# Decoder with state-space block, two attention layers and experts, one core: input in four loads, the first block's chain in chunks and halves, its rows stacked, and the experts' choice in quarters

## The chip, the core and the metric

The kernel runs on 1 core of a Trainium2 chip. Its engines have queues of their own: TensorE (PE in the profile; PEld is its weight load), VectorE (DVE), ScalarE (ACT), GpSimd (POOL), and SyncE (SP), which issues all DMAs here. The metric is the device time of one execution in microseconds, as a median over runs.

## The reference

T = 32 x 56 = 1792 tokens with 256 features pass six blocks; each is x = layernorm(x + block(x)): a state-space block, cross attention, a ternary feed-forward, self attention, cross attention, experts. The change touches the first and the last.

```python
# block 1
x = layer_norm(feat, ln_w, ln_b) @ in_proj_W.T             # 256 -> 96
x = silu(conv1d(x, conv_w, padding=1) + conv_b)            # 3 taps per channel, along 56 steps
dbc = x @ x_proj_W.T                                       # 96 -> 6 + 16 + 16
delta = softplus(dbc[..., :6] @ dt_proj_W.T + dt_proj_b) * 0.001
# per channel d (96) and state n (16), along the 56 steps:
#   h = exp(delta * A[d, n]) * h + delta * B[n] * x[d];  y[d] = sum_n h * C[n];  y += x * D
out = y @ out_proj_W.T + feat
# block 6
scores = sigmoid(x @ router_w)                             # 32 experts in 8 groups of 4
# each group's two best summed; 4 groups kept; 8 experts kept; weights normalised, times 2.5
routed = sum_e weight_e * (silu(x @ w_gate[e]) * (x @ w_up[e])) @ w_down[e]
out = routed + shared(x)                                   # 256 wide, laid out as 2 more experts
```

## The kernel before

It is written in one engine program each; semaphores are counted, and an engine runs its instructions in the written order. Tokens are laid out as 16 tiles of 112 (`TILE`), or 4 chunks of 448 columns (`CHUNK`).

**First block.** SyncE loads the input as one transfer (L398), then constants and weights. VectorE takes the statistics of 16 tiles (L591), ScalarE the root (L961), then tile by tile VectorE normalises (`xn`, L585, two buffers), TensorE transposes (L1505) and ScalarE writes `x_feat`. When all tiles are through, TensorE projects the four chunks to 96 channels (L1518), ScalarE copies them to `m_pad`, and VectorE convolves all 1792 columns in three instructions (L599 to L603). SiLU gives `m_u`; x-projection (L1524) and delta-projection (L1529) follow; `m_ud`, which is u times D, goes into the output's banks by an identity (L1533). Softplus is made on VectorE and ScalarE in halves of 896 columns: `m_t1`, `m_t2` (L615 to L618), exp, log and exp on ScalarE (L996 to L1002), a polynomial on VectorE (L626 to L637). It gives `m_delta` and `m_du`. Both are split into a leading part (fp32r) on ScalarE and a remainder on GpSimd (first half, L1308, L1311) or VectorE (second half, L643, L646).

**Scans.** 96 channels x 16 states are 1536 rows, 12 steps of 128. In step i TensorE spreads the rows of delta and du over 128 partitions (`spread_rows`, L1559, L1560: leading part and remainder for each, four matmuls a chunk, in bank pairs 4/5 and 6/7 that alternate by chunk). ScalarE reads a pair: exp into `m_da`, a copy into `m_dr`, two buffers each. GpSimd multiplies `m_dr` by `m_bb` into `m_dbu` (L1317), VectorE scans (L654) into one of four buffers `m_h` and multiplies it by `m_cc` (L657). After three steps TensorE sums their states into the output's banks (`add_states`, L1569); it is issued behind `spread_rows(4)`, `(7)`, `(10)` and at the end. The scan of step i from 4 on waits for `m_ymm`, the sum that frees its buffer: scan 4, 7 and 10 for the first, second and third.

**Last block.** TensorE makes the router's products of all 16 tiles into one bank (L1946). ScalarE takes the exponential, VectorE chooses for all tokens at once (L878 to L917), TensorE turns the weights, SyncE writes them to DRAM (`route_rows`) and reads back one row for each expert and chunk over 128 partitions (`e_tw`). GpSimd makes `e_xlo`, the remainder of the tokens, then those of the first weights. For each chunk 34 experts follow (`NEX`; 32 routed, then 2 shared with weight 1): TensorE `gate_up` (12 matmuls, L1961) and `down` (6, L1972) of fp32r in three products, VectorE `e_up` (L926), `e_h` (L930), `e_hlo` (L932), ScalarE SiLU, `e_hhi` and the weights' leading parts, GpSimd their remainders (L1469, L1474). TensorE stands two experts ahead with `gate_up`.

Of the kernel before, what the change touches and what calls it, by code (L numbers as in the profile page):

```python
# [19 lines left out]
T = NSEQ * S  # L20
# [12 lines left out]
MQ = MG // MR  # L33
H = 16
# [21 lines left out]
class Signal:  # L56
# [32 lines left out]
def build(nc, a, out, stages=6):  # L89
# [10 lines left out]
    def sig(name, credit=0):  # L100
# [23 lines left out]
    ln_rstd = sb("ln_rstd", [TILE, NT])  # L124
    phase_base = cursor[0]
# [14 lines left out]
    pad_base = cursor[0]  # L140
# [8 lines left out]
    m_ud = sb("m_ud", [DI, T])  # L149
# [7 lines left out]
    m_rep = sb("m_rep", [DI, MG, 128], F32R)  # L157
# [147 lines left out]
    rw_dram = nc.dram_tensor("route_rows", (NEX, T), F32, kind="Internal").ap()  # L305
# [3 lines left out]
    x_ld = sig("x_ld")  # L309
# [77 lines left out]
    def _(sp):  # L387
# [118 lines left out]
        sp.dma_start(r_wt[NE:NEX, :], a["c_ones"]).then_inc(w_ld[5].sem, 16)  # L506
# [11 lines left out]
        def load_routing(c, e, j):  # L518
            sp.wait_ge(e_upr.sem, e_upr.at(NEX * c + e - 1))
            sp.dma_start(e_tw[:, j, :], rw_dram[e, bass.ds(CHUNK * c, CHUNK)].partition_broadcast(128)  # L520
                         ).then_inc(e_tld[j].sem, 16)

        def load_chunk(c, last):

            with sp.Fori(0, NEX // 2 - 1) as i:
                for j in range(2):
                    e = 2 * i + j
                    load_routing(c, e, j)
                    load_gate_up(NEX * c + e + 2, e + 2, j)
# [23 lines left out]
    def _(dve):  # L553
# [11 lines left out]
        def norm(k):  # L565
# [16 lines left out]
            for t in range(NT):  # L582
                if k == 0 and t >= 2:
# [14 lines left out]
        dve.wait_ge(m_ev.sem, m_ev.at(NCH))  # L598
        v.tensor_scalar(m_c[:], m_pad[:, :, 0:S], m_cw[:, 0:1], m_cb[:, 0:1], ALU.mult, ALU.add).then_inc(ch.sem, ch.one())  # L599
        dve.wait_ge(ch.sem, ch.all())  # L600
        v.scalar_tensor_tensor(m_c[:], m_pad[:, :, 1:1 + S], m_cw[:, 1:2], m_c[:], ALU.mult, ALU.add).then_inc(ch.sem, ch.one())
        dve.wait_ge(ch.sem, ch.all())
        v.scalar_tensor_tensor(m_c[:], m_pad[:, :, 2:2 + S], m_cw[:, 2:3], m_c[:], ALU.mult, ALU.add  # L603
                               ).then_inc(m_convd.sem, 1)
        dve.wait_ge(m_exp.sem, m_exp.at(1))
        v.tensor_scalar(m_a[:], m_a[:], -1.0, None, ALU.mult).then_inc(ch.sem, ch.one())
        dve.wait_ge(m_silu.sem, m_silu.at(1))
        v.tensor_scalar(m_ud[:], m_u[:], m_dp[:, 0:1], None, ALU.mult).then_inc(m_silu.sem, 1)

        dve.wait_ge(m_mm.sem, m_mm.at(3 * NCH))  # L610
        half = lambda t, h: t[:, 2 * CHUNK * h:2 * CHUNK * h + 2 * CHUNK]
        for h in range(2):
            zt = ps[0:DI, 4 + 2 * h:6 + 2 * h, 0:CHUNK]
            v2 = lambda t: half(t, h).rearrange("p (c n) -> p c n", c=2)
# [332 lines left out]
        with dve.Fori(0, NCH - 1) as c:  # L947
            chunk(c, False)
# [1145 lines left out]
```

## Time and profile before

| | us |
|---|---|
| median of 3 runs (2730.57 to 2738.12) | 2734.81 |
| profiled execution | 2737.15 |
| its span, first to last instruction | 2735.4 |
| first scan starts, last scan starts | 105.71, 210.22 |
| first residual of block 1 | 223.29 |
| router's first product, first down product | 2138.02, 2196.89 |

The profile comes from one execution. A timeline row has the start, the busy time and the instruction, with xN where equal ones in a row are merged; in brackets stands the idle time of the engine before it and who ended it. Idle time of an engine that nobody waits for costs nothing. The granted TensorE clock, on average 0.923 of 2.4 GHz, is 1.00 or 0.50 in most stretches.

### The profile page before, as it was taken

How to read it: one execution, taken by the hardware profiler on the slowest of the kernel's cores; microseconds unless marked ns; L12 is line 12 of the kernel's file. 1: busy time of each engine (PE TensorE's matmuls, PEld its weight loads, DVE VectorE, ACT ScalarE, POOL GpSimd, SP SyncE). 2: the span in 40 equal slices, each digit the busy share in tenths (PEclk: the TensorE clock that was granted, in tenths of full speed). 3: DMA queues.
4: the chain of work that ended last, by engine and by line, in shares of the span. 5: the costliest groups of instructions: out<-in, count | busy, mean ns of one | idle time of the engine just before them, and what ended most of it. 6: DMA issues, size and time to landing. Idle time of an engine off the chain costs nothing. (4 is left out here: it accounts for less than half of the span.)

```text
span 2735.4 us, 48855 instructions
## 1 busy us (share of the span) xinstructions
PE 2458.7 (90%) x15001; PEld 1649.2 (60%) x15001; DVE 1633.8 (60%) x2577; ACT 1197.6 (44%) x2353; POOL 1439.9 (53%) x1231
## 2 busy tenths in 40 slices
PE   5667999699999999999999989888788589999997
PEld 2444666355555555555555745677666478888896
DVE  4896777556556565566555232566455556666655
ACT  3442222345555455554554021333333266666654
POOL 0461555466666666676665100355356156665664
PEclk8566999799999999999999999899689599999998
DMA  1000110000000000000000200000000055555564
GB/s 46 0 0 14 31 30 20 29 16 18 19 21 23 18 18 21 24 18 18 21 23 11 74 0 0 3 0 0 1 0 0 13 163 166 153 160 157 158 167 133
DMA packets 97663, 122.36 MB, mean 45 GB/s; under 512 B 18481, under 2 KB 75405, under 8 KB 97614
## 3 DMA queue, kind: packets, MB, share of 16 engines
q1 hardware_dynamic: 97614, 121.71, 15.8%
q8 instruction: 30, 0.49, 0.1%
q14 instruction: 19, 0.16, 0.0%
HBM read 112.12 MB, written 2.08 MB: 42 GB/s over the span
## 5 line engine op out<-in xcount | busy, mean ns | idle before, releaser
L1094 ACT ACTIVATE b_pt<-ps 125x448 f32<-125x448 f32 x768 | 393.9, 547 | 406.9 <-PE ps L1687 386.6
L1370 POOL TENSOR_TENSOR b_sum<-b_pt 125x448 f32<-125x448 f32 x384 | 432.2, 1146 | 216.0 <-PE ps L1712 196.5
L731 DVE TENSOR_REDUCE b_mx<-ps 128x1 f32<-128x500 f32 x672 | 402.1, 670 | 160.7 <-PE ps L1671 160.7
L1703 PE MATMUL ps<-b_pt,b_kvr 125*64 125x448 f32 x1536 | 331.0, 551 | 12.5 <-ACT q_ctx L956 12.5
L1685 PE MATMUL ps<-q_all,b_khi 128*125 (+1 forms) x768 | 300.8, 392 | 3.5 <-DMA b_q<-b_mrow 2.4
L1469 POOL TENSOR_TENSOR e_gulo<-e_wgu,e_guhi 128x512 fp32r<-128x512 f32 x136 | 192.0, 1412 | 171.8 <-ACT e_guhi L956 170.1
L1687 PE MATMUL ps<-b_q,b_klo 128*125 128x448 f32 x768 | 281.3, 366 | 0.0
L1671 PE MATMUL ps<-b_khi,b_q 96*128 96x500 f32 x672 | 255.0, 430 | 5.5 <-DVE b_khi L726 5.5
L1961 PE MATMUL ps<-e_xhi,e_guhi 128*128 (+1 forms) x544 | 201.4, 370 | 10.4 <-issue 10.4
L723 DVE TENSOR_TENSOR b_klo<-ps,b_khi 64x375 fp32r<-64x375 f32 x128 | 69.9, 546 | 235.0 <-ACT b_khi L956 233.0
L1961 PE MATMUL ps<-e_xhi,e_gulo 128*128 (+1 forms) x544 | 200.9, 369 | 0.0
L1961 PE MATMUL ps<-e_xlo,e_guhi 128*128 (+1 forms) x544 | 200.5, 369 | 0.0
L1703 PEld LDWEIGHTS ps<-b_pt,b_kvr 125*64 125x64 f32 x1536 | 95.8, 136 | 162.2 <-issue 120.6
L1427 POOL TENSOR_TENSOR n_km<-n_kf,n_hm 128x448 f32<-128x448 f32 x128 | 115.8, 936 | 145.5 <-ACT n_kf L956 145.5
L932 DVE TENSOR_TENSOR e_hlo<-e_h,e_hhi 128x448 fp32r<-128x448 f32 x136 | 128.0, 941 | 87.7 <-ACT e_hhi L956 87.7
L1685 PEld LDWEIGHTS ps<-q_all,b_khi 128*125 128x125 f32 x768 | 143.5, 187 | 53.2 <-issue 23.7
L1474 POOL TENSOR_TENSOR e_dlo<-e_wd,e_dhi 128x256 fp32r<-128x256 f32 x136 | 145.3, 1068 | 51.8 <-ACT e_dhi L956 51.8
L1671 PEld LDWEIGHTS ps<-b_khi,b_q 96*128 96x128 f32 x672 | 120.8, 191 | 84.4 <-issue 39.2
L699 DVE TENSOR_TENSOR a_prod<-ps,a_rope 96x448 f32<-96x448 f32 x256 | 141.7, 613 | 33.8 <-PE ps L1618 26.1
L1687 PEld LDWEIGHTS ps<-b_q,b_klo 128*125 128x125 f32 x768 | 144.4, 188 | 18.8
L1328 POOL TENSOR_TENSOR a_rot<-a_prod 96x448 f32<-96x448 f32 x64 | 73.6, 1150 | 150.4 <-PE ps L1627 97.4
L930 DVE TENSOR_TENSOR e_h<-e_up,e_act 128x448 f32<-128x448 f32 x136 | 112.3, 826 | 64.7 <-ACT e_act L1247 57.0
(265 smaller groups left out, 4903.8 us busy)
## 6 DMA issues: line engine op xcount, KB each, us to landing
e_wgu<-in_W_exp SPq DMA_DIRECT2D x136, 256.0 KB, 2.8
e_tw<-route_rows SPq DMA_DIRECT2D x136, 224.0 KB, 3.4
e_wd<-in_W_exp SPq DMA_DIRECT2D x136, 128.0 KB, 2.5
b_kv<-in_ctx SPq DMA_DIRECT2D x32, 375.0 KB
b_rrep<-b_rec SPq DMA_DIRECT2D x256, 28.0 KB, 1.8
a_wq<-in_Wq SPq DMA_DIRECT2D x16, 128.0 KB, 2.1
a_wo<-in_Wo_T SPq DMA_DIRECT2D x16, 128.0 KB, 2.1
x_tok<-in_x SPq DMA_DIRECT2D x1, 1792.0 KB, 9.3
```

The costliest lines, as they stand in the source:

```text
L699: ins = v.tensor_tensor(a_prod[:, q, k, :].rearrange("p (b s) -> p b s", s=S), ps[0:HALFQ, 2 * q + half, 0:CHUNK].rearrange("p (b s) -> p ...
L731: v.tensor_reduce(b_mx3[:, j, k // 3, k % 3:k % 3 + 1], ps[:, k % 3, 0:4 * KP], AX.X, ALU.max).then_inc(b_mxd.sem, 1)
L932: v.tensor_tensor(e_hlo[:, j, :], e_h[:, j, :], e_hhi[:, j, :].bitcast(F32), ALU.subtract).then_inc(e_hl.sem, 1)
L1094: nc.scalar.activation(b_pt[:, c % 4, CHUNK * g:CHUNK * g + CHUNK], ps[0:KP, 3 + (2 * c + g) % 3, 0:CHUNK], ACT.Exp).then_inc(b_exp.sem, 1)
L1370: ins = p.tensor_tensor(b_sum[:, half], b_pt[:, 2 * u % 4, half], b_pt[:, 2 * u % 4 + 1, half], ALU.add)
L1469: p.tensor_tensor(e_gulo[:, j, :], e_wgu[:, j, :], e_guhi[:, j, :].bitcast(F32), ALU.subtract).then_inc(e_gul.sem, 1)
L1474: p.tensor_tensor(e_dlo[:, j, :], e_wd[:, j, :], e_dhi[:, j, :].bitcast(F32), ALU.subtract).then_inc(e_dl.sem, 1)
L1671: mm(ps[:, r, 0:4 * KP], b_q[0:MROW, nj, 128 * i:128 * i + 128], b_khi[0:MROW, nj, 4 * KP * r:4 * KP * r + 4 * KP], start=True, stop=True) ...
L1685: mm(bank, b_khi[:, j, KP * c:KP * c + KP], q_all[:, :, bass.ds(S * b, S)].rearrange("p (i g) s -> p g i s", g=2)[:, g, :, :], start=True, ...
L1687: mm(bank, b_klo[:, j, KP * c:KP * c + KP], b_q[:, j, CHUNK * g:CHUNK * g + CHUNK], start=False, stop=True).then_inc(b_st.sem, 1)
L1703: ins = mm(ps[64 * g:64 * g + 64, 6, 0:CHUNK], b_kvr[:, c, :], b_pt[:, c % 4, CHUNK * g:CHUNK * g + CHUNK], start=c == 0, stop=c == KC - 1 ...
L1961: ins = mm(ps[:, 2 * w + j, 0:CHUNK], m, x, start=n == 0, stop=n == len(parts) - 1)
```

## The change

- The input comes in four loads, one per chunk; the first goes ahead of the three constants, three behind them. Statistics start per load. A square root on a dummy column is put ahead of ScalarE's first wait.
- TensorE projects chunk c as soon as its tiles are through, between the transposes. VectorE copies chunks 0 and 1 to `m_pad`, ScalarE chunks 2 and 3. Convolution, SiLU, x- and delta-projection run in two halves. `m_ud` is gone: a diagonal of D (`m_diag`) is the weight in place of the identity.
- Rows stacked: leading part and remainder stand in one tile of 128 partitions (`m_dla`, `m_dua`: 64 channels; `m_dlb`, `m_dub`: the other 32), so that one matmul sums both; `spread_rows` has two matmuls a chunk. All remainders are VectorE's; those of the last 32 channels come behind the first scan.
- `m_dr` is gone: VectorE multiplies from PSUM into `m_dbu` (`drive`), for the next step, between scan and product. The product with `m_cc` is shared: columns 0 to 1119 (`POOL_COLS`) GpSimd, the rest VectorE (`weigh`).
- Last block: the shared experts come first in each chunk, with weights of 1 from a constant; the choice is made per chunk. That of chunk 0 stands ahead of the experts; those of chunks 1 to 3 are cut into 20 parts, each behind one expert of the chunk before. The first weights are loaded, led and subtracted ahead of the last normalisation. The router's products go to four banks, and `e_xlo` follows by chunk. The loop over chunks is written out.

The core of the diff:

```diff
+        for c in range(NCH):
+            dve.wait_ge(x_ld[c].sem, x_ld[c].at(16))
+            for t in range(TPC * c, TPC * c + TPC):
+                v.bn_stats(ln_stats[:, t, :], x_tok[:, t, :]).then_inc(ln_st.sem, 1)
...
         act.wait_ge(c_ld.sem, c_ld.at(48))
+        nc.scalar.activation(ln_pre[:], ident[0:TILE, 0:1], ACT.Sqrt)
         norm(0)
...
+                if k == 0 and t in (7, 11, 15):
+                    project(t // 4 - 1)
...
+        def drive(i, c):
+
+            cols = slice(CHUNK * c, CHUNK * c + CHUNK)
+            dve.wait_ge(m_rpm.sem, m_rpm.at(NCH * i + c + 1))
+            v.tensor_tensor(m_dbu[:, i % 2, cols], ps[:, 5 + 2 * (c % 2), 0:CHUNK], m_bb[:, cols], ALU.mult).then_inc(m_dbe.sem, 1)
...
             if i >= 4:
                 dve.wait_ge(m_ymm.sem, m_ymm.at((i - 4) // MQ + 1))
...
+        for i in range(MG):
+            scan(i)
+            if i == 0:
+                remainders(0)
+                remainders(1)
+            if i + 1 < MG:
+                drive(i + 1, 0)
+                drive(i + 1, 1)
+            if i + 1 < MG:
+                drive(i + 1, 2)
+                drive(i + 1, 3)
+            weigh(i)
...
                 if NCH * i + c >= 2:
                     pe.wait_ge(m_rpe.sem, m_rpe.at(NCH * i + c - 1))
+                    pe.wait_ge(m_dbe.sem, m_dbe.at(NCH * i + c - 1))
...
         for i in range(MG):
-            pool.wait_ge(m_rpe.sem, m_rpe.at(NCH * (i + 1)))
-            if i >= 2:
-                pool.wait_ge(m_scan.sem, m_scan.at(i - 1))
-            p.tensor_tensor(m_dbu[:, i % 2, :], m_dr[:, i % 2, :], m_bb[:], ALU.mult).then_inc(m_dbu_rdy.sem, 1)
+            h = m_h[:, i % 4, 0:POOL_COLS]
+            pool.wait_ge(m_scan.sem, m_scan.at(i + 1))
+            p.tensor_tensor(h, h, m_cc[:, 0:POOL_COLS], ALU.mult).then_inc(m_hcp.sem, 1)
...
+            if not last:
+                for part in range(ROUTE_PARTS):
+                    expert(NEX * c + 2 + part, part % 2)
+                    choose(c + 1, part)
```

In the order of the instructions this shows as follows. TensorE, first block, from the transposes (`ident,xn`) to the x-projection (`m_u,m_xp`); before:

```order
1 L1505 MATMUL ps<-ident,xn 128x112 x32
2 L1514 MATMUL ps<-ident,m_al 128x12
3 L1518 MATMUL ps<-x_feat,m_in 96x448 x8
4 L1524 MATMUL ps<-m_u,m_xp 38x448 x4
5 L1529 MATMUL ps<-m_dbc,m_dt 96x448 x4
```

and now:

```order
1 L1626 MATMUL ps<-ident,xn 128x112 x16
2 L1612 MATMUL ps<-x_feat,m_in 96x448 x2
3 L1626 MATMUL ps<-ident,xn 128x112 x8
4 L1612 MATMUL ps<-x_feat,m_in 96x448 x2
5 L1626 MATMUL ps<-ident,xn 128x112 x8
6 L1612 MATMUL ps<-x_feat,m_in 96x448 x4
7 L1636 MATMUL ps<-ident,m_al 128x12
8 L1644 MATMUL ps<-m_u,m_xp 38x448 x2
9 L1648 MATMUL ps<-m_dbc,m_dt 96x448 x2
```

Two projections stand among the transposes, and the x-projection comes in two halves with the delta-projection between.

VectorE, scan loop, steps 2 to 4 (`m_h<-m_da,m_dbu` is a scan); before:

```order
51 L654 SCALAR_TENSOR_TENSOR m_h<-m_da,m_dbu 128x1792
52 L657 TENSOR_TENSOR m_h<-m_h,m_cc 128x1792
53 L654 SCALAR_TENSOR_TENSOR m_h<-m_da,m_dbu 128x1792
54 L657 TENSOR_TENSOR m_h<-m_h,m_cc 128x1792
55 L654 SCALAR_TENSOR_TENSOR m_h<-m_da,m_dbu 128x1792
```

and now:

```order
61 L701 SCALAR_TENSOR_TENSOR m_h<-m_da,m_dbu 128x1792
62 L693 TENSOR_TENSOR m_dbu<-ps,m_bb 128x448 x4
63 L708 TENSOR_TENSOR m_h<-m_h,m_cc 128x672
64 L701 SCALAR_TENSOR_TENSOR m_h<-m_da,m_dbu 128x1792
65 L693 TENSOR_TENSOR m_dbu<-ps,m_bb 128x448 x4
66 L708 TENSOR_TENSOR m_h<-m_h,m_cc 128x672
67 L701 SCALAR_TENSOR_TENSOR m_h<-m_da,m_dbu 128x1792
```

Between scan 3 (64) and scan 4 (67) stand the four products of step 4, which free TensorE's banks. TensorE at the same place, the end of `spread_rows(4)` and the first sum of states (`m_h,m_sum`), now:

```order
50 L1684 MATMUL ps<-m_dla,m_rep 128x448
51 L1684 MATMUL ps<-m_dua,m_rep 128x448
52 L1684 MATMUL ps<-m_dla,m_rep 128x448
53 L1684 MATMUL ps<-m_dua,m_rep 128x448
54 L1694 MATMUL ps<-m_h,m_sum 32x448 x12
55 L1684 MATMUL ps<-m_dlb,m_repb 128x448
```

The sum stands behind the same step's rows as before; what those rows wait for has changed, `m_dbe` of `drive` besides `m_rpe`.

## Rows read from the trace of the kernel before

**Rows 1.** The page: busy time, share of the span and instructions of each engine
```profile
PE 2458.7 (90%) x15001; PEld 1649.2 (60%) x15001; DVE 1633.8 (60%) x2577; ACT 1197.6 (44%) x2353; POOL 1439.9 (53%) x1231
```

**Rows 2.** VectorE's timeline from 0 us: start, us, instruction, xcount, [idle before <-releaser]
```profile
12.20 7.82 DVE L591 BATCH_NORM_STATS2 ln_stats<-x_tok  x16 [12.20 <-DMA x_tok<-in_x]
...
22.64 0.25 DVE L580 RECIPROCAL ln_rstd<-ln_std 112x16 f32<-112x16 f32 x1 [1.62 <-ACT ln_std L961]
```

**Rows 3.** ScalarE's timeline of the same stretch, columns as in 2
```profile
21.10 1.28 ACT L961 ACT_TABLE_LOAD   x1 [21.10 <-DVE ln_var L578]
...
64.48 0.95 ACT L996 ACTIVATE m_t<-m_t 96x896 f32<-96x896 f32 x1 [2.29 <-DVE m_t L618]
...
69.85 1.79 ACT L1002 ACTIVATE m_sq<-m_sq 96x896 f32<-96x896 f32 x2
```

**Rows 4.** TensorE's timeline of the same stretch
```profile
23.49 8.98 PE L1505 MATMUL ps<-ident,xn 112*128 112x112 f32 x32 [23.49 <-DVE xn L585]
...
32.60 8.27 PE L1518 MATMUL ps<-x_feat,m_in 128*96 128x448 f32 x16
```

**Rows 5.** The projection's line by itself: ns shortest/median/longest, first and last start
```profile
L1518 PE MATMUL ps<-x_feat,m_in x16: 539/539/1062, 32.6 to 40.3; 128*96 128x448 f32 x16
```

**Rows 6.** Timeline of VectorE, from the convolution to the first scan
```profile
41.48 1.21 DVE L599 TENSOR_SCALAR m_c<-m_pad,m_cw,m_cb 96x1792 f32<-96x1792 f32 x1 [9.52 <-ACT m_pad L956]
...
57.88 1.15 DVE L615 TENSOR_SCALAR m_t<-ps,m_dtb 96x896 f32<-96x896 f32 x1 [8.04 <-PE ps L1529]
...
70.83 1.09 DVE L626 TENSOR_TENSOR m_t<-m_t,m_sq 96x896 f32<-96x896 f32 x1 [4.74 <-ACT m_sq L1002]
...
82.12 2.84 DVE L628 TENSOR_TENSOR m_sq<-m_t 96x896 f32<-96x896 f32 x1
...
105.71 3.89 DVE L654 TENSOR_TENSOR_SCAN m_h<-m_da,m_dbu 128x1792 f32<-128x1792 f32 x1 [8.84 <-POOL m_dbu L1317]
```

**Rows 7.** Timeline of GpSimd, 0 to 155 us
```profile
83.98 2.91 POOL L1311 TENSOR_TENSOR m_dulo<-m_du,m_duhi 96x896 fp32r<-96x896 f32 x1
...
134.25 7.61 POOL L1317 TENSOR_TENSOR m_dbu<-m_dr,m_bb 128x1792 f32<-128x1792 f32 x1 [1.87 <-ACT m_dr L956]
```

**Rows 8.** Timeline of VectorE, scan loop, a middle and the last step
```profile
138.10 5.65 DVE L657 TENSOR_TENSOR m_h<-m_h,m_cc 128x1792 f32<-128x1792 f32 x1
...
210.22 3.88 DVE L654 TENSOR_TENSOR_SCAN m_h<-m_da,m_dbu 128x1792 f32<-128x1792 f32 x1
```

**Rows 9.** Timeline of TensorE, two of the four sums of states
```profile
165.26 3.75 PE L1569 MATMUL ps<-m_h,m_sum 128*32 128x448 f32 x24
...
191.52 5.96 PE L1569 MATMUL ps<-m_h,m_sum 128*32 128x448 f32 x24 [1.32 <-DVE m_h L657]
```

**Rows 10.** The line e_up of the last block by itself (columns as in 5)
```profile
L926 DVE TENSOR_TENSOR e_up<-ps,e_tw x136: 607/624/627, 2194.9 to 2714.6; 128x448 f32<-128x448 f32 x136
```

**Rows 11.** TensorE's timeline, 2095 to 2205 us, router to first expert
```profile
2138.02 12.12 PE L1946 MATMUL ps<-r_w,x_feat 128*112 128x32 f32 x64 [0.79 <-ACT x_feat L956]
...
2160.57 0.71 PE L1961 MATMUL ps<-e_xhi,e_guhi 128*128 128x448 f32 x1 [10.43 <-issue]
...
2180.35 3.17 PE L1993 MATMUL ps<-ident,r_m 112*32 112x112 f32 x16 [11.89 <-DVE r_m L917]
...
2196.89 1.11 PE L1972 MATMUL ps<-e_hhi,e_dhi 128*128 128x448 f32 x2 [13.37 <-ACT e_hhi L956]
```

**Rows 12.** VectorE's timeline, 2110 to 2205 us
```profile
2150.88 1.75 DVE L878 TENSOR_SCALAR r_s<-r_m 112x512 f32<-112x512 f32 x1 [15.91 <-ACT r_m L1270]
...
2194.89 0.62 DVE L926 TENSOR_TENSOR e_up<-ps,e_tw 128x448 f32<-128x448 f32 x1 [14.59 <-DMA e_tw<-route_rows]
```

**Rows 13.** Windows: length, busy us of each engine, granted clock, DMA share, GB/s
```profile
2350.00:2400.00 50.00, 50.00 (x242) 44.28 (x241) 32.20 (x41) 35.29 (x61) 31.98 (x28) 1.00 0.61 164
```

**Rows 14.** Waits from 2200 us on: who waited for whom: us, times, longest
```profile
DVE e_h L930 <- ACT e_act L1247: 57.0, 51, 3.4
...
DVE e_up L926 <- PE ps L1961: 37.9, 57, 2.1
```

More of the change, by code:

```diff
@@ new lines, in keep_choice @@
+        def keep_choice(c):
+            cols = slice(CHUNK * c, CHUNK * c + CHUNK)
+            sp.wait_ge(r_te.sem, r_te.at(c + 1))
+            sp.dma_start(rw_dram[:, cols], r_wt[:, cols]).then_inc(r_st.sem, 16)
+        def load_chunk(c, last):
+            cols = slice(CHUNK * c, CHUNK * c + CHUNK)
+            for e in range(2):
+                load_routing(c, a["c_ones"][e, cols], e, e)
+                load_gate_up(NEX * c + e + 2, e, e)
+                load_down(NEX * c + e + 1, 0 if e else NE + 1, 1 - e)
+            if c == 0:
+                keep_choice(0)
+            sp.wait_ge(r_st.sem, r_st.at(16 * (c + 1)))
+            for lo, hi in ((1, NEX // 2 - 2), (NEX // 2 - 2, NEX // 2 - 1)):
+                with sp.Fori(lo, hi) as i:
+                    for j in range(2):
+                        e = 2 * i + j
+                        load_routing(c, rw_dram[e - 2, cols], e, j)
+                        load_gate_up(NEX * c + e + 2, e, j)
+                        load_down(NEX * c + e + 1, e - 1, 1 - j)
+                if lo == 1 and not last:
+                    keep_choice(c + 1)
@@ L921, in _ @@
+        for part in range(ROUTE_PARTS):
+            choose(0, part)
         dve.wait_ge(xn_rdy.sem, xn_rdy.at(6 * NT))
@@ L937, in chunk @@
             expert(NEX * c + 1, 1)
-            with dve.Fori(1, NEX // 2) as i:
+            if not last:
+                for part in range(ROUTE_PARTS):
+                    expert(NEX * c + 2 + part, part % 2)
+                    choose(c + 1, part)
+            with dve.Fori(1 if last else 1 + ROUTE_PARTS // 2, NEX // 2) as i:
                 for j in range(2):
@@ L946, in _ @@
         expert(0, 0)
-        with dve.Fori(0, NCH - 1) as c:
-            chunk(c, False)
-        chunk(NCH - 1, True)
+        for c in range(NCH):
+            chunk(c, c == NCH - 1)
         norm(6)
@@ L1023, in _ @@
                                      ps[:, bank, 0:CHUNK].rearrange("p (b s) -> p b s", s=S)[:, :, 1:S],
[L1024 to L1025 removed]
+                                     ACT.Exp, scale=m_a[:, g:g + 1]).then_inc(m_rpe.sem, 1)
+            if i == 0:
+                for h in range(2):
+                    copy(half(m_dlb[64:96], h), m_delta[64:DI, NSEQ // 2 * h:NSEQ // 2 * h + NSEQ // 2, :].rearrange("p a b -> p (a b)")
+                         ).then_inc(m_hib.sem, 1)
+                    copy(half(m_dub[64:96], h), half(m_du[64:DI], h)).then_inc(m_hib.sem, 1)
         act.wait_ge(m_ymm.sem, m_ymm.at(MR))
@@ L2005, in chunk @@
                     gate_up(c, 4 * i + e + 2, e % 2)
+            if not last:
+                turn_choice(c + 1)
+            if c == 0:
+                pe.wait_ge(e_xl.sem, e_xl.at(NCH))
             for e in range(NEX - 5, NEX - 1):
@@ L2015, in chunk @@
             turn_outputs(c)
-        pe.wait_ge(r_te.sem, r_te.at(NCH))
-        pe.wait_ge(e_xl.sem, e_xl.at(NCH))
-        with pe.Fori(0, NCH - 1) as c:
-            chunk(c, False)
-        chunk(NCH - 1, True)
+        for c in range(NCH):
+            chunk(c, c == NCH - 1)
         norm(6)
```

446 lines of the change are left out of this document (254 added, 192 removed).

## The prediction, made before the changed kernel had run

> **What bounds the kernel now.** I read the page first: TensorE is busy 90% of the span [rows 1], but the change lies in two places where it isn't the bound, the first block (to 223 us) and the step from the router to the first expert of the last block. So I read the engines' timelines there, then the waits among the experts.
>
> In the first block one chain runs through all engines. VectorE gets the input at 12.20 and needs 7.82 us for its 16 statistics; a table load stands between them and the normalisation [rows 2, 3]. Transposes and projections follow one another [rows 4], then convolution (41.48), softplus (57.88), polynomial (70.83) and, at 105.71, the first of 12 scans [rows 6]. From there the scans start every 9.5 us, up to 210.22 [rows 6, 8]. There VectorE's product takes 5.65 us where 1792 columns at the scale of its shorter rows need 2.0; GpSimd's product lasts 7.61 where it needs 4.0 [rows 7, 8]. Each stands still while the other runs: 3.88 + 2.0 + 4.0 is a step, less 0.4.
>
> In the last block TensorE ends the router's products at 2150.1, waits for GpSimd and for the choice of experts, which VectorE begins at 2150.88, and starts the first down product at 2196.89 [rows 11, 12]. After that TensorE is full [rows 13].
>
> All sums are in the profiled execution (span 2735.4, 2737.15 with what lies around it, 2.3 above the median of 2734.81); differences are taken off the median.
>
> **1. Start to projection.** A quarter of the input should be there by about 6.5 us, the last one no earlier than 12.2, since the same bytes pass the same queue; the last four of 16 statistics (2.0 us) come behind it: 14.2 for 20.0, so 5.8 earlier (4 to 6.3, as three constants go ahead of three of the loads). The root's table load of 1.28 us [rows 3] goes ahead of the wait: 1.3. First transposes at 16.4.
>
> The projections now stand between transposes. A chunk is four instructions; 16 took 8.27 us in all, and they come in two lengths that differ by two, 539 and 1062 ns [rows 4, 5], so a chunk costs 1.5 to 3.0 us, on average 2.1. TensorE runs transposes for 8.98 us because it waits for VectorE at each pair; each projection put between lets VectorE get one pair ahead, which gives 0.5 back. Last projection: 16.4 + 9.0 + 4 x 2.3 - 1.0 = 33.6 (32 to 36), for 40.9: nothing beyond the 7.1 of the start. The gain comes behind it, from halves. The second half's convolution (2.85) ends at 37.0; the first half's SiLU, x-projection and delta-projection (0.95, 3.0, 3.0 at the lower clock) run from 35.4 on, beside it; the second half's softplus ends about 51.3, for 64.46. ScalarE's exp, log, exp with two table loads between (64.48 to 70.8 [rows 3]) stay: the polynomial starts at 57.7 for 70.83, **13.1 earlier** (10 to 17).
>
> **2. Polynomial to first scan.** Before 34.9 us. The first half takes 10.2, then two remainders of 1.1 that GpSimd had taken (3 us each [rows 7]); in exchange VectorE isn't stopped by GpSimd (2.84 for 1.09 in [rows 6], 3.5 in all). Second half with remainders: 12.4. Then four products from PSUM, of which the third and fourth wait for TensorE, 3.3. Total 28.2, **6.7 earlier**; the 4 us product of GpSimd before the first scan is gone.
>
> **3. The 12 scans.** A step is now scan 3.88; four products from PSUM (0.62 each by e_up, the same shape [rows 10]); a product of 672 columns, 0.86. TensorE has two bank pairs, so chunk 3 waits for VectorE's product of chunk 1: two matmuls at 0.37 us a pass and their latency put the four products at 3.2 in place of 2.2. Step: 7.9 (7.35 at the upper clock). GpSimd's 1120 columns are 4.0 x 1120/1792 = 2.5, beside the four products. That e_up never took over 627 ns among GpSimd's subtractions [rows 10] says that an operand from PSUM leaves GpSimd alone. The Trainium skill (SBUF — State Buffer, Who interferes with whom) says the same: two inputs in SBUF contend with a GpSimd that reads SBUF, one input does not.
>
> Two things take this back. First, behind scan 0 stand four remainders (4.2 us, two inputs in SBUF) with GpSimd's 2.5 in between: that step is 14.6. Second, **a wait takes the removed one's place.** Scan 4 reuses the buffer of scan 0 and waits for the first sum of states; on TensorE that sum stands behind the spread rows of step 4, and their chunks 2 and 3 now wait for VectorE's products of step 4, which stand behind scan 3. Before, they waited only for scan 2, so the sum was long done. Now: 2.6 us after scan 3 ends, plus the sum, which took 3.75 us behind 3 us of other matmuls and 5.96 from rest [rows 9]; I take 5.0, since 1.9 us of matmuls go ahead. Scan 4 then starts at 7.65 and not at 4.0 after scan 3: 3.65 lost, and again at scans 7 and 10. Queued behind the waiting scan are VectorE's next products, and TensorE waits for those. Loop: 14.6 + 7 x 7.9 + 3 x 11.55 = 104.5, as before (105.71 to 210.22): **0** (-10 to +3). Behind the last scan GpSimd's share shows: 0.86 + 2.6 for 2.0, **+1.4**.
>
> **4. Router to first expert.** TensorE's router products stay (12.12). The leading parts and remainders of the first weights move into the end of the block before, where ScalarE has only the last residual to wait for (three copies, 1.6 us by their columns, beside TensorE's last product); GpSimd's remainders meet the seven small instructions of the statistics there: +0.7 (0 to 2, the length of one of them). The first gate-up products start at 2150.2 for 2160.57 [rows 11]. The first quarter's choice starts at 2141.4. All four took 29.4 us [rows 11, 12]; a quarter is 7.4, and 2 us of fixed parts: 9.3, plus the four subtractions of GpSimd (2.2 each), up to 7. It ends near 2158, as TensorE ends both gate-ups. Transposes 0.8, ScalarE's copy and table load 1.9, SiLU, product and leading part 1.7: the first down product at 2162.7 for 2196.89, **34.1 earlier** (30 to 36). The first two experts are the shared ones, whose weights of 1 come from a constant, so the 14.59 us wait for routing rows [rows 12] goes; the third expert's row is written and read back by 2166.5, ahead of 2168.5.
>
> **5. Among the experts.** The other three choices are cut into 20 parts and stand between experts on VectorE, one each in 60 of 136. TensorE is full there [rows 13]: 3.66 us of matmuls an expert, 3.75 in fact. VectorE's idle time that can be used is 57.0 + 37.9 us over 136 [rows 14], 0.70 each. A part is 9.3/20 = 0.47, but its small products have two inputs in SBUF and can each wait for a GpSimd subtraction. By columns, from the 4.0 us for 1792 [rows 7], these are 1.3 and 0.7 us, half of an expert's time; a wait is half of one, and half of the parts meet one or two: 0.35 more. 0.82 for 0.70 gives 0.12 x 60 = **+7** (0, if all is hidden; 20, if half of the idle time can't be used). Three groups of transposes on a full TensorE: **+1.5**.
>
> **Sum.** -13.1 - 6.7 + 0 + 1.4 + 0.7 - 34.1 + 7 + 1.5 = -43.3: 2734.8 - 43.3 = **2691.5**.
>
> **Rivals.** (a) *The sums of states hardly cost.* If TensorE has the upper level of its clock (2.4 GHz) there, a sum is 3.0 to 3.75, a step 7.35, the first step 14.0, a step with a sum 9.7: 94.6, 10 less; projections at that level give 3.5 more: 2678. For it: 165.26 in [rows 9] was such a sum. Against it: two passes a chunk for four leave TensorE idler than before. The Trainium skill (TensorE: Matmul & The Clock Gate, What's actually happening) has the default throttled and sustained activity releasing it; by that the idler loop stays low. 0.18.
>
> (b) *The parts of the choice are dear.* If a part costs VectorE 0.35 beyond its idle time and not 0.12: +14, 2705.5. For it: the chain product, leading part, remainder, next product of [rows 14] has only ScalarE's table loads as slack, in 51 of 136. 0.15.
>
> (c) *The products from PSUM do meet GpSimd's lock.* Then 2.2 us lie in series in 10 steps: 2713. Against it [rows 10]. 0.04.
>
> (d) *Slower than before.* One mechanism: each small product of a part waits for a GpSimd subtraction, two or three times a part. It decides from (43.3 + 7)/60 = 0.84 us an expert; at 0.95 it is 2741. Against it: GpSimd holds the port half of the time, so such a part would have to meet a full subtraction nearly each time, and 7 of the 20 parts have a single small product or none with two inputs in SBUF. 0.03.
>
> (e) *The chain doesn't get shorter*, because each half waits for the other's copies on ScalarE: gain to the polynomial only 7: 2697.5, within the forecast's range. 0.10 with (a to d) absent.
>
> **Chances.** Forecast 0.50, (a) 0.18, (b) 0.15, (c) 0.04, (d) 0.03, (e) 0.10. The range goes from below (a) to just above (b) and (c): 2670 to 2714. A change of 0.3% (8 us) is about what can be told from none: faster by more 0.95, within 0.02, slower 0.03.
>
> **What would show it.** First scan at 86 (82 to 90) in the timeline; steps of 7.9 but 11.5 before scans 4, 7 and 10, where VectorE idles and names the sum of states; four products from PSUM of 0.62 each. First down product about 34 us earlier against the last normalisation; e_tw of the third expert without a wait; three experts' groups in which TensorE shows gaps of 0.1 to 0.2. Wrong, if no wait for the sum of states shows, if the choice ends after TensorE's gate-ups, or if the stretch of the experts grows by over 20 us.

## Result and profile after the change

The changed kernel takes 2686.4 us (median of 4 runs, 2679.1 to 2692.8), the kernel before beside it 2732.7: ratio 0.9834, 95% interval 0.9802 to 0.9865. The prediction was 2691.5, faster. The profiled execution took 2692.8, the highest of the four, with a span of 2691.0; spans give -44.4 where the prediction had -43.3, and the medians -46.3.

| Landmark (profiled execution) | before | after | difference |
| --- | --- | --- | --- |
| first scan starts | 105.71 | 84.72 | -21.0 |
| last scan starts | 210.22 | 188.75 | -21.5 |
| first residual of the first block | 223.29 | 202.84 | -20.5 |
| router's products start | 2138.02 | 2114.74 | -23.3 |
| first down product of the experts | 2196.89 | 2139.07 | -57.8 |
| end of the span | 2735.4 | 2691.0 | -44.4 |

I read the first block, the step to the experts and the experts one after the other. VectorE's timeline of the first block (start, length, operation, in brackets the idle time before it and who ended it), the answer to [rows 2, 6]:

```profile
6.14 1.41 DVE L625 BATCH_NORM_STATS2 ln_stats<-x_tok 112x6 f32<-112x256 f32 x4 [6.14 <-DMA x_tok<-in_x]
10.18 1.41 DVE L625 BATCH_NORM_STATS2 ln_stats<-x_tok 112x6 f32<-112x256 f32 x4 [2.63 <-DMA x_tok<-in_x]
12.05 2.71 DVE L625 BATCH_NORM_STATS2 ln_stats<-x_tok 112x6 f32<-112x256 f32 x8 [0.46 <-DMA x_tok<-in_x]
...
16.03 0.25 DVE L604 RECIPROCAL ln_rstd<-ln_std 112x16 f32<-112x16 f32 x1 [0.28 <-ACT ln_std L1061]
...
31.66 0.74 DVE L640 TENSOR_SCALAR m_c<-m_pad,m_cw,m_cb 96x896 f32<-96x896 f32 x1 [0.16 <-ACT m_pad L1056]
...
49.01 1.09 DVE L656 TENSOR_TENSOR m_t<-m_t,m_t 96x896 f32<-96x896 f32 x1
...
56.54 1.09 DVE L666 TENSOR_TENSOR m_t<-m_t,m_sq 96x896 f32<-96x896 f32 x1 [4.72 <-ACT m_sq L1104]
...
89.65 3.42 DVE L716 TENSOR_TENSOR m_dub<-m_du,m_dub 32x896 fp32r<-32x896 f32 x1
...
99.06 3.88 DVE L701 TENSOR_TENSOR_SCAN m_h<-m_da,m_dbu 128x1792 f32<-128x1792 f32 x1
102.86 1.13 DVE L693 TENSOR_TENSOR m_dbu<-ps,m_bb 128x448 f32<-128x448 f32 x2
104.68 1.37 DVE L693 TENSOR_TENSOR m_dbu<-ps,m_bb 128x448 f32<-128x448 f32 x2 [0.69 <-PE ps L1684]
105.97 0.85 DVE L708 TENSOR_TENSOR m_h<-m_h,m_cc 128x672 f32<-128x672 f32 x1
106.73 3.88 DVE L701 TENSOR_TENSOR_SCAN m_h<-m_da,m_dbu 128x1792 f32<-128x1792 f32 x1
...
126.37 3.89 DVE L701 TENSOR_TENSOR_SCAN m_h<-m_da,m_dbu 128x1792 f32<-128x1792 f32 x1 [4.11 <-PE ps L1694]
```

The scans start at 84.72, 99.06, 106.73, 114.46, 126.37, 134.10, 141.82, 153.71, 161.43, 169.16, 181.03 and 188.75: a first step of 14.3, steps of 7.7, and 11.9 ahead of scans 4, 7 and 10, where VectorE waits 4.1 us and names the sum of states. The sum on TensorE, and GpSimd's share, the answer to [rows 7, 9]. Behind scans 1 to 10 that share runs beside VectorE's products from PSUM, and neither is held. Behind scan 0 it runs beside remainders with two inputs in SBUF, and both are: GpSimd's share takes 3.37 us for 2.58, and VectorE's remainder at 89.65 takes 3.42 where the one behind it takes 1.08.

```profile
120.76 5.45 PE L1694 MATMUL ps<-m_h,m_sum 128*32 128x448 f32 x24
```

```profile
88.76 3.37 POOL L1426 TENSOR_TENSOR m_h<-m_h,m_cc 128x1120 f32<-128x1120 f32 x1 [77.30 <-DVE m_h L701]
103.02 2.58 POOL L1426 TENSOR_TENSOR m_h<-m_h,m_cc 128x1120 f32<-128x1120 f32 x1 [10.89 <-DVE m_h L701]
```

From the router to the experts on TensorE and VectorE, the answer to [rows 11, 12]:

```profile
2114.74 12.13 PE L2072 MATMUL ps<-r_w,x_feat 128*112 128x32 f32 x64 [0.79 <-ACT x_feat L1056]
2126.68 0.72 PE L2088 MATMUL ps<-e_xhi,e_guhi 128*128 128x448 f32 x1
...
2134.69 0.54 PE L2125 MATMUL ps<-ident,r_m 112*32 112x112 f32 x4 [0.30 <-DVE r_m L1013]
2139.07 0.98 PE L2099 MATMUL ps<-e_hhi,e_dhi 128*128 128x448 f32 x2 [3.84 <-ACT e_hhi L1056]
```

```profile
2118.32 1.88 DVE L963 TENSOR_SCALAR r_s<-r_m 112x128 f32<-112x128 f32 x1 [6.64 <-ACT r_m L1376]
...
2134.25 0.29 DVE L1013 TENSOR_TENSOR r_m<-r_m,r_rden 112x128 f32<-112x128 f32 x1
```

Router to first down product is 24.3 us for 58.9: -34.5.

The experts are where the text of the prediction has a hole. Their stretch, first down product to end, grew from 538.5 to 551.9. Waits from 2160 on, summed (who waits for what: us, times, longest), the answer to [rows 14]:

```profile
DVE e_up L1023 <- PE ps L2088: 37.2, 53, 2.1
...
DVE e_up L1023 <- DMA e_tw<-route_rows: 16.8, 3, 5.8
ACT e_guhi L1056 <- DMA e_wgu<-in_W_exp: 14.5, 6, 4.8
DVE e_h L1027 <- ACT e_act L1356: 10.9, 13, 2.0
```

Three waits for routing rows, 5.3 to 5.8 us each, one per chunk with a successor. SyncE's queue at the first, then VectorE and TensorE:

```profile
2245.10 0.33 SPq L528 DMA_DIRECT2D e_wd<-in_W_exp  x1
2252.39 0.36 SPq L538 DMA_DIRECT2D route_rows<-r_wt  x1
2252.84 0.37 SPq L532 DMA_DIRECT2D e_tw<-route_rows  x1
2253.26 0.42 SPq L523 DMA_DIRECT2D e_wgu<-in_W_exp  x1
```

```profile
2250.11 0.99 DVE L1029 TENSOR_TENSOR e_hlo<-e_h,e_hhi 128x448 fp32r<-128x448 f32 x1 [0.65 <-ACT e_hhi L1056]
2256.36 0.62 DVE L1023 TENSOR_TENSOR e_up<-ps,e_tw 128x448 f32<-128x448 f32 x1 [5.26 <-DMA e_tw<-route_rows]
```

```profile
2251.24 0.55 PE L2125 MATMUL ps<-ident,r_m 112*32 112x112 f32 x4
2258.52 0.97 PE L2099 MATMUL ps<-e_hhi,e_dhi 128*128 128x448 f32 x2 [3.07 <-ACT e_hhi L1056]
```

SyncE issues nothing from 2245.4 to 2252.4. `keep_choice(c + 1)` stands between the loads for experts 29 and 30 and waits for `r_te`, ScalarE's copy of the transposes that TensorE makes at 2251.2; SyncE runs two experts ahead of TensorE, so it gets there 7 us early, and weights and routing rows of the next experts queue behind it.

### The profile page after: what moved, and what is told of

Its sections match the earlier page's. It is cut to its first block and busy times, and to the rows that moved or that the text cites. A ratio compares the mean times of both kernels' runs of the same rounds, so it can differ in the third digit from the quotient of the medians.

```text
span 2691.0 us, 48051 instructions
## 1 busy us (share of the span) xinstructions
PE 2433.3 (90%) x14905; PEld 1627.5 (60%) x14905; DVE 1631.8 (61%) x2699; ACT 1129.7 (42%) x2275; POOL 1387.5 (52%) x1230
## 5 line engine op out<-in xcount | busy, mean ns | idle before, releaser
L1829 PE MATMUL ps<-b_pt,b_kvr 125*64 125x448 f32 x1536 | 331.0, 551 | 12.7 <-ACT q_ctx L1056 12.7
L2088 PE MATMUL ps<-e_xlo,e_guhi 128*128 128x448 f32 x544 | 202.6, 372 | 0.0
L2088 PE MATMUL ps<-e_xhi,e_gulo 128*128 128x448 f32 x544 | 202.5, 372 | 0.0
L2088 PE MATMUL ps<-e_xhi,e_guhi 128*128 128x448 f32 x544 | 202.5, 372 | 0.0
L1029 DVE TENSOR_TENSOR e_hlo<-e_h,e_hhi 128x448 fp32r<-128x448 f32 x136 | 119.0, 875 | 87.9 <-ACT e_hhi L1056 87.9
L1056 ACT ACTIVATE e_hhi<-e_h 128x448 fp32r<-128x448 f32 x136 | 78.6, 578 | 134.3 <-DVE e_h L1027 134.3
```

The costliest lines, as they stand in the source:

```text
L1029: v.tensor_tensor(e_hlo[:, j, :], e_h[:, j, :], e_hhi[:, j, :].bitcast(F32), ALU.subtract).then_inc(e_hl.sem, 1)
L1829: ins = mm(ps[64 * g:64 * g + 64, 6, 0:CHUNK], b_kvr[:, c, :], b_pt[:, c % 4, CHUNK * g:CHUNK * g + CHUNK], start=c == 0, stop=c == KC - 1 ...
L2088: ins = mm(ps[:, 2 * w + j, 0:CHUNK], m, x, start=n == 0, stop=n == len(parts) - 1)
```

## The experiments

In all of them "steps" are the distances between the first down products of neighbouring experts; 3.66 us is a full TensorE.

**1. The store of the routing rows behind the loads.**

```diff
-            for lo, hi in ((1, NEX // 2 - 2), (NEX // 2 - 2, NEX // 2 - 1)):
+            for lo, hi in ((1, NEX // 2 - 1),):
                 with sp.Fori(lo, hi) as i:
...
-                if lo == 1 and not last:
-                    keep_choice(c + 1)
+            if not last:
+                keep_choice(c + 1)
```

> The changed kernel with one edit: SyncE's store of the next chunk's routing rows, which waits for TensorE's transposes and ScalarE's copy, stands behind the loads of experts 30 and 31 instead of ahead of them. Theory (the wait sits in the queue): in the changed kernel SyncE issued nothing from 2245.4 to 2252.4, VectorE waited 5.26, 5.83 and 5.67 us for e_tw, and the steps of experts 30 and 31 took 6.96 and 5.30 us, 7.24 and 5.10, 7.10 and 6.55 in place of two times 3.67: 4.9, 5.0 and 6.3 us lost. All of it goes: -16, 2670 for 2686.4. Rival (TensorE's gap comes from the transposes of the choice, with their wait for its last part): the gaps stay, 2686. Second rival (only shifted: the store now delays the loads of the next chunk's first experts): -8 or less.

Measured: 2670.3 (2665.7 to 2675.7), ratio to before 0.9759 (0.9742 to 0.9777), -16.1 against the changed kernel (the stretch of the experts is 535.7 us for 551.9, 16.2 less). No wait for a DMA is left among VectorE's waits; the steps of experts 30 and 31 are 3.74 and 3.66. Waits of this kernel's VectorE from 2120 on:

```profile
DVE e_hlo L1029 <- ACT e_hhi L1056: 87.7, 136, 0.6
DVE e_up L1023 <- PE ps L2088: 40.1, 60, 1.0
DVE e_h L1027 <- ACT e_act L1356: 16.5, 18, 2.6
```

The theory holds to the microsecond, both rivals fall: the transposes stand where they stood.

**2. The sum of states between chunks 1 and 2.**

```diff
         def spread_rows(i, states=None):
...
             for c in range(NCH):
+                if c == 2 and states is not None:
+                    add_states(states)
```

> The changed kernel with one edit: on TensorE the sum of states stands between chunk 1 and chunk 2 of the rows of steps 4, 7 and 10, not behind chunk 3. Its inputs are done at 114.5, TensorE idles there from 115 to 119.0, and a sum took 5.4 us. Theory (scans 4, 7 and 10 wait because the sum stands behind rows that wait for VectorE): the sum runs 115 to 120.4, the products of chunks 2 and 3 come 1.4 us later, scan 4 starts 9.2 us after scan 3 and not 11.9: -2.7 each, -8 in all, 2678 for 2686.4; loop of 12 scans 96 us for 104.0. Rival (the delayed rows cost what the sum gains): less than 1 us each, 2684.

Measured: 2679.0 (2674.1 to 2682.9), ratio 0.9794 (0.9773 to 0.9815), -7.4 against the changed kernel. Scan 4 starts 7.19 us after scan 3, less than a step without a sum (7.7). TensorE and VectorE there:

```profile
115.87 3.46 PE L1696 MATMUL ps<-m_h,m_sum 128*32 128x448 f32 x24
119.94 0.44 PE L1686 MATMUL ps<-m_dla,m_rep 128*128 128x448 f32 x1 [0.61 <-DVE m_dbu L693]
```

```profile
119.19 1.13 DVE L693 TENSOR_TENSOR m_dbu<-ps,m_bb 128x448 f32<-128x448 f32 x2
120.62 1.16 DVE L693 TENSOR_TENSOR m_dbu<-ps,m_bb 128x448 f32<-128x448 f32 x2 [0.30 <-PE ps L1686]
121.70 0.96 DVE L708 TENSOR_TENSOR m_h<-m_h,m_cc 128x672 f32<-128x672 f32 x1
122.58 3.88 DVE L701 TENSOR_TENSOR_SCAN m_h<-m_da,m_dbu 128x1792 f32<-128x1792 f32 x1
```

The wait is gone, and more than expected. TensorE's clock has two levels here, 1.2 and 2.4 GHz. From 115.9 to 119.3 us, over the sum, the granted clock is 0.92, and at the rows behind it 1.00, where the changed kernel has 0.57 over its first sum and 0.50 at those rows. So the three sums took 3.46, 4.09 and 3.21 and not 5.4, and the rows of chunk 2 0.44 and 0.37 for 0.71 and 0.57. The loop is 89.9 us long (85.66 to 175.54) for 104.0. The last sum, again behind 8.6 idle us, takes 5.8. The first residual comes 12.7 us earlier by the two traces, and the median says 7.4. Part of the gap is the changed kernel's profiled execution, 6.4 us above its own median: in the traces of experiments 1, 3 and 4, whose lines in this block are the same, the first residual is at 199.5 to 201.1 and the gain 9.4 to 11.0. What takes the rest isn't shown.

**3. Without the parts of the choice**, on top of 1.

```diff
                     expert(NEX * c + 2 + part, part % 2)
-                    choose(c + 1, part)
+                    if part >= ROUTE_PARTS - 2:
+                        choose(c + 1, part)
```

> As e1_keep_late, and of the choice for chunks 1 to 3 only the last two of its 20 parts are computed (their routing weights are not those of the reference): what the other 18 parts cost among the experts. My prediction's term was 0.12 us for each of 60 experts, +7: then 7 us less than e1_keep_late. Its rival (b), 0.35 us each: 21 less. From the trace of the changed kernel, the experts with a part behind them took about 3.80 us for 3.66, but those of the kernel before 3.75: 0.05 to 0.14 each, 3 to 8 less than e1_keep_late.

Measured: 2664.7 (2662.2 to 2665.2), 5.6 less than experiment 1; the experts' stretch 530.0 for 535.7, 5.7 less. For the 54 parts left out that is 0.11 us each. Two steps without a part hide some of it: the first is 6.14 us for 5.29, and the second of the last chunk 5.32 for 3.78, and both lengths also occur in runs that have all parts. By the steps from the third of a chunk on, in the three chunks with parts, it is 8.6 us, 0.16 each. The term was +7, rival (b) was 21. In experiment 1 the steps with a part are 3.72 to 3.99, but for two of 4.77 and 4.63; in the last chunk, which has none, a full step is 3.66.

**4. Only the first block's part, and 7. only the last block's part.** The kernel before with the lines of the change that lie ahead of the first attention layer, or with the others; at the seam only the size of the routing table or the name of the input's semaphore needs a line:

```diff
 # only the first block: the routing table keeps the rows of all experts
     rw_dram = nc.dram_tensor("route_rows", (NEX, T), F32, kind="Internal").ap()
 # only the last block: one load of the input
     x_ld = sig("x_ld")
```

> The kernel before with only the first block's part of the change (four loads, projections by chunks, halves, stacked rows, products from PSUM). Theory, by the terms of the prediction: -13.1 -6.7 +0 +1.4 = -18.4; by the trace of the changed kernel, where the first residual starts at 202.84 for 223.29, -20.5: 2712 for 2732.7. Rival (the two parts help or hurt each other, by TensorE's clock in between): more than 3 us off that, since the changed kernel as a whole gained 46 and its last block 24 by its trace.

> The kernel before with only the last block's part of the change (choice by chunks in 20 parts, shared experts first, early first weights). If the parts add up: the whole change is worth -46.3 and e4_first_block -21.3 to -23.4 (2711.39 for 2732.7 and 2734.8), so -24: 2709 for 2733. By the trace of the changed kernel: first down product 34.5 earlier against the router, +13.4 among the experts, +0.6 ahead of the router: -20.5, 2712. The prediction's own terms: +0.7 -34.1 +7 +1.5 = -24.9.

Measured: 2711.4 (2709.7 to 2712.4), ratio 0.9915 (0.9898 to 0.9931), and 2709.6 (2708.0 to 2710.5), ratio 0.9920 (0.9901 to 0.9939). Against 2734.8 and 2732.5 of the kernel before, measured beside each, these are -23.4 and -22.9, together -46.3, which is what the whole measured. The parts add up, as far as intervals of about 5 us either way can tell. The stretch of the experts in the second is 555.3, with three steps of 7.46 to 7.67 at SyncE's wait.

**5. Both edits of 1 and 2**, nothing else.

> The changed kernel with both edits, the store of the routing rows behind the loads (e1_keep_late) and the sum of states between chunks 1 and 2 (e2_sum_mid). They lie 2000 us apart: if each is worth what it measured alone (-16.1 and -7.4 against 2686.4), 2663. If e2_sum_mid's gain is what its trace shows in the first block (first residual at 190.1 for 202.8, -12.7), 2658. Rival (one takes the other's gain, through TensorE's clock): 2668 or more.

Measured: 2662.8 (2655.3 to 2666.7), ratio 0.9745 (0.9724 to 0.9765). They add by their medians.

**6. TensorE kept busy in the scan loop**, on top of 5: three matmuls with weights of zero into the banks of the sums.

```diff
                 if c == 2 and states is not None:
                     add_states(states)
+                elif c == 2 and i:
+                    for w in range(3):
+                        mm(ps[0:32 - DG, w, 0:CHUNK], m_sum[:, 0:32 - DG], m_cc[:, 0:CHUNK],
+                           start=False, stop=False, skip_group_check=True)
```

> As e5_both, and in the steps without a sum of states TensorE runs three matmuls of 24 columns of zeros between chunks 1 and 2 of the rows, adding nothing to the sums, where it otherwise idles 4.0 us. Theory (the third and fourth product wait for TensorE, which is at the lower level of its clock because it idles): the rows of the later chunks run at 0.21 us a pass and not 0.37, the wait falls from 0.74 to 0.3, as in the one step of e2_sum_mid that had a sum in that place (7.19 for 7.7 us): 8 steps by 0.5, -4 against e5_both. Rival (three such matmuls take 4.5 us at the lower level, more than the 4.0 of idle time, and the clock does not rise): +0.5 to +1 a step, +4 to +8.

Measured: 2654.7 (2648.7 to 2660.3), ratio 0.9724 (0.9706 to 0.9741), 8.1 less than 5: twice the expected 4. TensorE (the added matmuls are L1674) in steps 2 and 3:

```profile
97.17 4.46 PE L1674 MATMUL ps<-m_cc,m_sum 128*24 128x448 f32 x6
101.56 0.47 PE L1690 MATMUL ps<-m_dlb,m_repb 64*128 64x448 f32 x1
...
104.15 2.44 PE L1674 MATMUL ps<-m_cc,m_sum 128*24 128x448 f32 x6
108.66 0.45 PE L1690 MATMUL ps<-m_dla,m_rep 128*128 128x448 f32 x1 [2.07 <-DVE m_dbu L693]
```

The three of step 2 take 4.46 us, mostly at the lower level, those of step 3 2.44. From there on TensorE is at the upper level in most of the loop, but not in all of it: from 131 to 137.5 us the granted clock is 0.74 and a sum takes longer,

```profile
133.18 4.30 PE L1700 MATMUL ps<-m_h,m_sum 128*32 128x448 f32 x24
```

and from 145.9 to 148 it is 0.50. Steps are 7.18 for 7.7; scan 1 to scan 11 takes 72.4 for 75.6. So 3.2 of the 8.1 lie in the loop, near the 4 expected. The rest lies ahead of the added work and behind it (first scan at 82.40 for 85.73, last sum 4.85 for 6.00). No line there differs, and experiment 9, with the same lines up to the first scan, has that scan at 84.91; the ranges of 5 and 6 overlap. What the added matmuls are worth by themselves is what the loop shows, 3.2.

**8. The input in one load again**, on the changed kernel.

```diff
-        load_x(0)
+        sp.dma_start(x_tok[:], a["x"].rearrange("(t p) d -> p t d", p=TILE)).then_inc(x_ld[0].sem, 16)
```

> The changed kernel with the input in one load again, ahead of the constants, all else as it is. The term of the prediction: the statistics end at 20.0 in place of 14.2 (in the changed kernel 14.8), so all behind them 5.3 later, first scan at 90.0 for 84.7: 2691.7 for 2686.4. Rival (TensorE's projections or the halves take part of it back): 2 to 3 only.

Measured: 2689.4 (2685.5 to 2696.1), +3.0; first scan at 88.02, 3.3 later. VectorE at its start:

```profile
12.21 5.33 DVE L624 BATCH_NORM_STATS2 ln_stats<-x_tok 112x6 f32<-112x256 f32 x16 [12.21 <-DMA x_tok<-in_x]
```

The rival is the one that holds, for another reason than it gave: the same 16 statistics take 5.33 us and not the 7.82 of [rows 2]. The change also wrote their loop out, and that, not the loads, brought 2.5 of the 5.3. The statistics end at 17.54 for 14.76, so the loads bring 2.8 there. By medians the ranges overlap, and the traces of experiments 1 to 5, with the four loads, have the first scan at 85.2 to 85.8 and not at 84.7: there the loads are worth 2.2 to 3.3.

**9. GpSimd's share 1344 columns**, on top of 6.

```diff
-POOL_COLS = 1120
+POOL_COLS = 1344
```

> As e6_warm (2654.7), with GpSimd's share of the product after each scan raised from 1120 to 1344 columns. In e6_warm GpSimd's share runs from 0.2 to 2.8 us after a scan's end, beside VectorE's products from PSUM (1.13 and 1.16 for two each), and VectorE's own share (two inputs in SBUF) starts at 2.4. Theory (products from PSUM don't meet GpSimd's lock, products with two inputs in SBUF do): GpSimd's share takes 3.1 and ends at 3.3, VectorE's 448 columns wait for it and end at 3.9 in place of 3.4: 0.4 to 0.5 a step, 11 steps, +5: 2660. Rival (no lock for either, by columns alone): 224 columns less on VectorE, -0.25 a step, -3: 2652.

Measured: 2658.5 (2656.2 to 2664.6), +3.8; steps of 7.42 for 7.18. VectorE, then GpSimd:

```profile
112.13 1.16 DVE L693 TENSOR_TENSOR m_dbu<-ps,m_bb 128x448 f32<-128x448 f32 x2 [0.30 <-PE ps L1690]
113.20 1.20 DVE L708 TENSOR_TENSOR m_h<-m_h,m_cc 128x448 f32<-128x448 f32 x1
```

```profile
110.86 3.06 POOL L1426 TENSOR_TENSOR m_h<-m_h,m_cc 128x1344 f32<-128x1344 f32 x1 [4.36 <-DVE m_h L701]
```

VectorE's share of 448 columns takes 1.20 us where 672 took 0.85 in the changed kernel: it waits for GpSimd's end at 113.92. The products from PSUM of the same size, beside the same GpSimd instruction, take their usual 1.13 to 1.16 for two. That the two wait for each other was expected; the cost a step, 0.24, is half of what I had said. Scan 1 to scan 11 takes 74.2 us for 72.4, so 1.8 of the 3.8 lie in the loop; the first scan is at 84.91 for 82.40, ahead of any line that differs.

**10. Without the early square root, and 11. without the projections among the transposes**, both on top of 6.

```diff
-        nc.scalar.activation(ln_pre[:], ident[0:TILE, 0:1], ACT.Sqrt)
...
-                if k == 0 and t in (7, 11, 15):
-                    project(t // 4 - 1)
```

(10 takes out the first line alone, 11 the other two, with all four projections, and VectorE's two copies, behind the transposes.)

> As e6_warm, without the square root on a dummy column at the head of ScalarE. The prediction's term: the table load of 1.28 us then stands between the statistics and the root: first scan and the end 1.3 later, 2656. Rival (ScalarE loads that table ahead of its wait in any case, or another load fills the time): 0.

> As e6_warm, with all 16 transposes pairs ahead of all four projections, and VectorE's two copies behind its normalisation, as in the kernel before; the halves of convolution, SiLU, x- and delta-projection stay. The prediction said that the projections among the transposes bring nothing by themselves and the halves the gain: first scan within 1 us of e6_warm's 82.4, 2655. Rival (the projections put between transposes hold the chain's gain, as the first half's convolution starts before the last projection): transposes end at 25.5, the projections of 1.5 to 2.1 us a chunk at 31.5 to 34, the first half's convolution starts at about 29.5 to 31 for 28.4 and the second half's with the last copy: +1 to +3, up to 2658.

Measured: 2657.0 (2653.7 to 2658.8), +2.3, and 2658.9 (2651.2 to 2660.3), +4.2; neither stands clear of 2654.7 (2648.7 to 2660.3) by medians alone. (9, 10 and 11 were measured with a median of 2729.4 for the kernel before, 6 with 2732.5.) In 10 the load is where the term had put it, ScalarE's timeline:

```profile
15.94 1.28 ACT L1061 ACT_TABLE_LOAD   x1 [15.94 <-DVE ln_var L602]
17.24 0.21 ACT L1061 ACTIVATE ln_std<-ln_var 112x16 f32<-112x16 f32 x1
```

The reciprocal comes 1.3 us later. In 11 the second half's convolution starts at 34.26 for 31.66, but the difference of softplus is not settled: the last instruction of the first one starts 26.5 us after the reciprocal, against 24.3 in 6, and 26.7 in the changed kernel with the projections among the transposes. TensorE's level in the x- and delta-projection moves that by as much as the edit. The two traces in which TensorE is at the upper level in the first half's x-projection, 1.70 us for its four instructions, are those of 6 and 11: there the polynomial starts 38.1 and 40.3 us after the reciprocal, so the projections among the transposes bring 2.2. In the traces of the changed kernel and of experiments 1 to 5 and 8 to 10, with the projections there too but 2.2 to 3.2 us in that place, it is 40.4 to 41.3, and the first scan of 11, at 84.78, is as early as the earliest of theirs (84.72). What putting projections between transposes brings stays open between 0 and 3 us.

## Why the prediction was right, and where it wasn't

The time (2691.5 for 2686.4) and the sign were right; the sum of the last block was not made of the terms that I gave.

- **Start to projection: right in kind, one term with a wrong reason.** Statistics ended at 14.76 for 14.2. I put the 5.8 us to the loads; experiment 8 shows about 3 for them (2.8 at the statistics) and 2.5 for the written-out loop. Last projection at 31.04 for 33.6: I had taken 2.3 us a chunk; it was 2.58 for the first, then 1.67, and 3.17 for the last two together, TensorE being at the upper level. Polynomial at 56.54 for 57.7, so -14.3 for -13.1. The softplus of the second half ended at 50.1 for 51.3; rival (e) is out.
- **Polynomial to first scan: right.** 28.18 for 28.2.
- **The loop: right, with its wait; its length partly by luck.** In the profiled execution 104.03 for 104.5, first step 14.3 for 14.6, steps 7.7 for 7.9, 11.9 for 11.55 with a sum, which was 5.4 for 5.0. Experiment 2 shows the wait by taking it away. Rival (a) needs the upper level in the loop. In this trace it didn't come by itself, but in others with the same lines it came for a part: the loops of experiments 1, 3, 4 and 8 take 100.8, 100.7, 101.0 and 102.1 us. Two sums of experiment 1:

```profile
147.89 5.17 PE L1694 MATMUL ps<-m_h,m_sum 128*32 128x448 f32 x24
174.41 3.86 PE L1694 MATMUL ps<-m_h,m_sum 128*32 128x448 f32 x24
```

So the term that I had at 0 was -0.5 in the profiled execution and -2.4 to -3.8 in these, four tenths at most of the 10 that the rival gave. Experiments 2 and 6 show what the upper level is worth when work brings it. The Trainium skill (TensorE: Matmul & The Clock Gate, What's actually happening) has the clock throttled by default and released by sustained activity. The changed kernel's trace agrees, with sums of 5.4 us in the idler loop, and so does filling it: sums of 3.2 to 4.3.
- **Rival (c), products from PSUM in GpSimd's lock: refuted,** by 1.13 us for two beside a running GpSimd, as SBUF — State Buffer, Who interferes with whom, of the Trainium skill had it; experiment 9 shows the other half, that two inputs in SBUF do wait.
- **Behind the last scan:** residual 14.1 us after it for 13.1: +1.0 for +1.4.
- **Router to first expert: right.** -34.5 for -34.1; ahead of the router +0.6 for +0.7 (last output products to its transposes 5.57 for 5.00).
- **Among the experts: wrong.** The term was +7 for the parts and +1.5 for transposes, 8.5; measured +13.4, and made differently. The parts cost 5.7 by the stretch (experiment 3; 8.6 by the steps alone). SyncE's wait cost 16.2 (experiment 1: 551.9 for 535.7), a term that was missing: I costed the store of chunk 0 and looked at the order on VectorE and TensorE, but not at what `keep_choice` of the later chunks is queued ahead of. And 8.5 came back that I had at nothing: without parts and without the wait the stretch is 530.0 for 538.5. About 4.9 of it lie at the ends of the chunks: in the kernel before the three changes of chunk cost 17.0 us over full steps (5.1, 6.8, 5.1), in experiment 3 12.1, and in experiment 1 10.6. Another 4.4 lie inside the second and the third chunk, where every fourth step is 3.9 us in the kernel before and 3.66 in experiment 3; the first step, 6.14 for 5.51, takes 0.6 back. In the kernel before TensorE stood still there twice, 0.97 and 2.57 us, in the changed one once, 1.87; rows of the kernel before:

```profile
2327.86 0.67 PE L1972 MATMUL ps<-e_hhi,e_dhi 128*128 128x448 f32 x2 [0.97 <-ACT e_hhi L956]
...
2334.63 0.67 PE L1972 MATMUL ps<-e_hhi,e_dhi 128*128 128x448 f32 x2 [2.57 <-ACT e_hhi L956]
```

In the kernel before, the last chunk stands outside the loop over the chunks, and its full steps are 3.66 too; that speaks for the written-out loop. But the first chunk of experiment 3 is written out as well and keeps its steps of 3.9. Whether the written-out loop over the chunks does it or something else in the new order wasn't tried. So the closeness of 2691.5 to 2686.4 owes something to two misses of opposite sign, +16.2 and -8.5, and to a difference of 2.6 us, between the two traces, in a layer that the change doesn't touch. Without SyncE's wait the kernel is at 2670.3 (experiment 1), the lower end of the range given.

## What to carry to other kernels

A DMA that waits for a result must not stand in a queue ahead of loads that run in advance: ask how far that queue is ahead of the engine it waits for, and put it behind what it would hold up (here 16 us for two moved lines). When a producer's instruction stands behind work that now waits for the consumer, move it into the idle time in front of that work; it may run faster for it, too. Ask of every loop that a change writes out what the writing out alone brings.

## What the runs showed that I had not expected

- A VectorE loop of one short instruction costs more than the instruction: 16 statistics 7.82 us in the loop, 5.33 written out, 0.49 and 0.33 apiece.
- Useless matmuls paid: 2.4 to 4.5 us of zeros in a 7.7 us step lifted TensorE's level in most of the loop and made the steps 0.5 shorter.
- The same code runs at either level, for a cause that wasn't found. The router's 64 products took 12.1 us in nine of the thirteen profiles, 11.1 in experiment 9 and 9.1 in experiments 3, 5 and 6; the layer ahead of it, untouched by every edit, took between 159.5 and 167.6 us, normalisation to normalisation. All that lies between the first residual of block 1 and the router took 1904 to 1915. One profiled execution is good for a mechanism, but not for 3 us.
